# Attention beside a mixture of experts on eight cores: first expert and router in plain fp32, other places in PSUM and other steps for v, the gates and the maxima

## The chip, the cores and the metric

The kernel runs on the 8 cores of one Trainium2 chip, the same program on each, with no exchange between them. The metric is the device time in microseconds (us) of the slowest core. Smaller is better.

## What is computed

A layer norm feeds an attention and a mixture of experts, both from the same normed input, and both are added to the input.

```python
xn = layernorm(x)                                   # x: 4 x 1024 x 128
q = xn @ Wq.T; kv = xn @ Wkv_down.T                 # 8 heads of 32; latent 64
k = kv @ Wk_up.T; v = kv @ Wv_up.T
attn = softmax(q k^T / sqrt(32)) v                  # all 1024 keys, per head
probs = softmax(xn @ router_w + router_b)           # 9 columns: 8 experts and "same"
gates = probs where among the top 2, else 0
y_e = gelu(xn @ w1[e]) @ w2[e]                      # e = 0..7, 128 -> 512 -> 128
out = x + attn @ Wo.T + sum_e gates[e] y_e + gates[8] xn
```

## The kernel before

**Work split.** Each core takes one half (512 tokens, W) of one batch entry's 1024 tokens (T). It computes keys and values of all 1024 tokens, and queries, router and experts of its own 512. All eight experts are computed for every token and weighted by the gates.

**Numbers.** A matmul on plain fp32 operands is issued as two recorded passes. Where the kernel can, it writes an operand as the sum of a high part in fp32r and a low part (`low`: whole minus high), and multiplies low x high, high x high, high x low (`split3`, three matmuls, lines L194 to L196). The high part is a cast on ScalarE, the low part a subtraction on VectorE or GpSimd.

**Head.** SyncE and ScalarE issue the loads: x in three pieces (`x_in`), `kvw` (the kv weights), `const` (Wq, Wo, router), the experts `w_f` in order (L210). VectorE takes the moments (`moments`, L433), ScalarE the square root (`deviations`), VectorE the reciprocal and the norm; TensorE transposes x (`turn_x`) into PSUM, ScalarE casts `xhi` from it, VectorE makes `xlo`. TensorE multiplies the two kv weights into one (L651). `warm_up` issues matmuls that nothing reads.

**Steps.** The middle of the kernel is one loop over steps s = 0..35, written out on each engine in its own program order. In step s TensorE does `up(s)` (a quarter of one expert's first layer, four per expert), then the units that `AT_STEP` puts there, then `down(s - 4)` (a quarter of the second layer, accumulated in bank 2 or 3, `DOWN`). ScalarE does the gelu of every quarter (`hf`, and `h_hi` for quarters 0 and 1, which go through `split3`; quarters 2 and 3 and their weights are plain fp32, L689). Units are: q; the transposes of the other half ("other"); k for each group of 4 heads (g); v; the gates' transpose; 16 units of maxima (`max`: four small matmuls of high parts into banks 4 to 7, L748, then `reduce_max` over them on VectorE, L527); and the turn of the maxima (L758). Each unit that reads a bank counts up `aux_read`, and `READ` gives the order of the reads. q, k and v use the banks 4 to 7 in pairs (`PAIR`), so the first maxima wait for the second v.

**Gates.** The router (L657) runs behind q; `route` picks the top two on VectorE in steps 2 to 4; the gates are transposed, written to DRAM (L234) and broadcast to all partitions in three DMAs (`gbc`, L238). VectorE multiplies each expert's output by its gates (`gate(e)`, L551) from step 10 on, four steps apart; GpSimd adds it to `acc` (L277).

**SyncE's queue.** After the loads SyncE issues, in this order: 12 copies of q's parts into `qst` (L228) after q's read; the gates; their broadcast; 12 copies into `kst`; 12 and 12 for group 1; and one row of maxima per group (L245). A queue issues in program order: what waits holds up what is behind it.

**Attention.** 16 blocks i (2 groups x 8 blocks of 128 keys). TensorE does the scores of four heads (L774) into four banks, ScalarE the exponentials in three instructions (`ST`: heads 0 and 1 together, 2, 3; L413), TensorE the product with v (L797), two blocks behind. VectorE adds up the blocks (`add_up`, L607). The last matmuls with `ones` (L811) give the denominators; VectorE transposes them (L579), inverts, and scales (L599); the projection (L817) and one addition (L622) end the kernel.

Of the kernel before, what the change touches and what calls it, by code (L numbers as in the profile page):

```python
# [19 lines left out]
WARM_UPS = (12, 2)  # L20
# [12 lines left out]

UP = (0, 1)
DOWN = (2, 3)
AUX = 4
PAIR = {("q",): 4, ("k", 0): 6, ("k", 1): 4, ("v", 0): 6, ("v", 1): 4}
WKV_BANK = 7
ST = ((0, (0, 1)), (4, (2,)), (5, (3,)))
# [10 lines left out]

def maxima(g):

    return [("max", g, qt, kh) for qt in range(OT) for kh in range(2)]
# [3 lines left out]
READ = ([("q",), ("k", 0), ("k", 1), ("gates",)] + maxima(0) + maxima(1)[:1] + [("turn", 0)] + maxima(1)[1:]  # L57
        + [("turn", 1)])
# [5 lines left out]
AT_STEP[22] = [("turn", 0)]  # L64
TURN_1_AT = 1
FIRST_SCORES = {S + 1: (0,), S + 3: (1, 2)}
GATE_CHUNK = 2
ROUTE = {2: "probabilities", 3: "first", 4: "second"}
# [7 lines left out]
def build(nc, x_d, xT_d, w_d, kvw_d, const_d, out_d):  # L76
    gates_d = nc.dram_tensor("gates_d", (E1 * OT, 128), fp32, kind="Internal").ap()
    ctx = ExitStack()
    with ctx:
# [9 lines left out]
        warm = sb("warm", [128, 4])  # L89
# [17 lines left out]

        with ExitStack() as part:
# [10 lines left out]

            same = x[:, OT:TT, :].rearrange("p t d -> p (t d)")  # L120
# [4 lines left out]
            kvw = sb("kvw", [R, D + 2 * H * HD], at=part)  # L125
# [4 lines left out]
            rw_hi = sb("rw_hi", [D, RWP], f32r, part)  # L130
            rw_lo = sb("rw_lo", [D, RWP], f32r, part)
# [22 lines left out]
        ones_set, eps_set, zeroed, ident_set, rank_set, rw_zeroed = (  # L154
            sem("ones_set"), sem("eps_set"), sem("zeroed"), sem("ident_set"), sem("rank_set"), sem("rw_zeroed"))
        ones_in = sem("ones_in")
        chain = sem("chain")
        var_set, std_set, recip_set, xn_set = sem("var_set"), sem("std_set"), sem("recip_set"), sem("xn_set")
        xn_act, x_turned, xhi_set, xlo_set = sem("xn_act"), sem("x_turned"), sem("xhi_set"), sem("xlo_set")
        wkv_done, wkv_hi_set, wkv_split = sem("wkv_done"), sem("wkv_hi_set"), sem("wkv_split")  # L160
        small_hi_set, rw_split, wq_split = sem("small_hi_set"), sem("rw_split"), sem("wq_split")
# [8 lines left out]
        turn_ready, gatesT_ready = sem("turn_ready"), sem("gatesT_ready")  # L170
# [16 lines left out]
        def sums_upto(i):  # L187

            g, c = divmod(i, KC)
            return LAST_SUMMED[0] * g + max(c, 1)  # L190
# [6 lines left out]

        X_PIECES = ((slice(0, W // 2), DOWN[0], slice(0, W // 2)), (slice(W // 2, W), DOWN[1], slice(0, W // 2)),
# [7 lines left out]
        def _(sp):  # L206
            xv = x_d.rearrange("(t p) d -> p t d", p=128)

# [3 lines left out]
            sp.dma_start(x[:, 0:2, :], xv[:, 0:2, :]).then_inc(x_in[0], 16)  # L212
            sp.dma_start(kvw[:, :], kvw_d).then_inc(kvw_in, 16)
            sp.dma_start(x[:, OT:TT, :], xv[:, OT:TT, :]).then_inc(x_in[2], 16)
            load_expert(0)
# [4 lines left out]
            load_expert(2)  # L220
# [22 lines left out]
            for g in range(G):  # L243
                sp.wait_ge(aux_read, count(("turn", g)))
# [7 lines left out]
        def _(pool):  # L252
# [10 lines left out]
            def split_w1(e):  # L263
                pool.wait_ge(w1_hi_set, e + 1)
                low(w1_lo[:, e % 2, :], w_f[:, e, 0:F], w1_hi[:, e % 2, :]).then_inc(w1_split, 1)

            def split_w2(e):
                pool.wait_ge(w2_hi_set, e + 1)
# [10 lines left out]
            pool.wait_ge(small_hi_set, 1)  # L279
            low(wq_lo[:, :], const[:, 0:QW], wq_hi[:, :]).then_inc(wq_split, 1)  # L280
            split_w1(0)
            for e in range(E):
                if e + 1 < E:
                    split_w1(e + 1)
                split_w2(e)
# [340 lines left out]
        def _(pe):  # L626
# [151 lines left out]
            for s in range(S + FC):  # L778
# [4 lines left out]
                if s == 0:  # L783
                    up(s)
# [95 lines left out]
```

## Time and profile before

| what | value |
|---|---|
| time, median of 2 runs | 137.5 us (137.48 to 137.52) |
| profiled execution, its own time | 136.36 us |
| span of its slowest core (core 4) | 134.1 us |
| spans of the 8 cores | 131.6 to 134.1 us |
| TensorE busy, share of the span | 120.7 us, 90% |
| VectorE busy | 101.2 us, 75% |
| ScalarE busy | 79.8 us, 59% |
| GpSimd busy | 43.8 us, 33% |

The span runs from a core's first instruction to its last. The time of the execution is a little longer, because of what lies around the spans. In the views, PE is TensorE (PEld its weight loads), DVE VectorE, ACT ScalarE, POOL GpSimd, SP SyncE, and a q behind a name the queue of its DMAs. Lines like L527 are lines of the kernel before. A line such as "x2" joins neighbours of one kind: two for one fp32 matmul.

### The profile page before, as it was taken

Reading aid. Unit: us, or ns where it says so; the run is one execution under the profiler, and the core shown is the slowest. Engines: PE = TensorE matmul, PEld = TensorE weight load, DVE = VectorE, ACT = ScalarE, POOL = GpSimd, SP = SyncE. Lnnn points to the kernel's source line nnn. Section 1 sums busy time; section 2 is a strip of 40 time slices with the busy share of each in tenths; the row PEclk is TensorE's granted clock in tenths of the full one; section 3 lists DMA queues with packets and bytes.
Section 4 is the critical chain, followed back from the end, with each engine's and each line's share of the span. In section 5 each row is a group of like instructions: output and inputs, shape, how many; then the busy total and the mean of one; then the engine's idle time right before and its main releaser. Section 6 shows DMA issues by size and latency. Waiting matters only on the chain.

```text
span 134.1 us, 1664 instructions; the slowest of 8 cores (131.6 to 134.1 us)
## 1 busy us (share of the span) xinstructions
PE 120.7 (90%) x575; PEld 68.9 (51%) x575; DVE 101.2 (75%) x125; ACT 79.8 (59%) x135; POOL 43.8 (33%) x43
## 2 busy tenths in 40 slices
PE   6879999999898999799789998699999999999572
PEld 6718975887454655456346564363434332443130
DVE  0652554698668969897776969893999989999882
ACT  4233798695282556428256275149999996979200
POOL 2021209063057675894815539416000000000000
PEclk9975557999999999999999999999999999999999
DMA  4899996310048999549900000000000000000002
GB/s 91 162 282 320 341 347 193 91 42 0 6 84 182 428 271 258 132 99 210 205 17 0 0 0 0 0 0 7 0 0 0 0 0 5 0 0 2 0 0 78
DMA packets 5815, 12.92 MB, mean 96 GB/s; under 512 B 1132, under 2 KB 2544, under 8 KB 5680
## 3 DMA queue, kind: packets, MB, share of 16 engines
q1 hardware_dynamic: 5248, 12.29, 32.8%
q10 hardware_dynamic: 560, 0.53, 1.9%
q8 instruction: 4, 0.07, 0.2%
q14 instruction: 3, 0.02, 0.1%
HBM read 7.78 MB, written 0.28 MB: 60 GB/s over the span
## 4 chain that ended last, share of the span: by engine, by line
PE 58%; DVE 25%; ACT 5%; DMA 5%; issue 4%; SPq 0%; DVEq 0%
DVE sums L607 10%; PE psum L689 9%; PE psum L194 9%; DVE halfmax L527 9%; PE psum L196 8%; PE psum L195 8%; PE psum L774 7%; PE psum L797 6%; PE psum L748 5%; DMA kvw<-kvw_dram 5%; ACT P L413 2%; PE psum L651 1%; PE psum L704 1%; DVE denT L579 1%; ACT L358 1%
## 5 line engine op out<-in xcount | busy, mean ns | idle before, releaser
L527 DVE TENSOR_REDUCE halfmax<-psum 128x4 f32<-128x2048 f32 x16 | 36.7, 2292 | 10.0 <-PE psum L748 10.0
L413 ACT ACTIVATE P<-psum 128x512 f32<-128x512 f32 (+1 forms) x48 | 32.9, 740 | 7.6 <-PE psum L774 6.7
L388 ACT ACTIVATE hf<-psum 128x512 f32<-128x512 f32 x32 | 19.2, 599 | 14.1 <-PE psum L196 13.9
L261 POOL TENSOR_TENSOR w_lo<-w_f,w_hi 128x512 fp32r<-128x512 f32 (+1 forms) x16 | 16.1, 1010 | 31.7 <-ACT w_hi L330 26.2
L607 DVE TENSOR_TENSOR sums<-sums,P 128x2048 f32<-128x2048 f32 x11 | 25.2, 2290 | 1.0
L774 PE MATMUL psum<-qst,kst 97*128 97x512 f32 x64 | 20.7, 433 | 0.3 <-ACT P L413 0.3
L194 PE MATMUL psum<-xhi,w_lo 128*128 128x512 f32 x32 | 19.3, 602 | 0.0
L774 PEld LDWEIGHTS psum<-qst,kst 97*128 97x128 f32 x64 | 11.0, 188 | 15.9 <-ACT P L413 14.2
L797 PE MATMUL psum<-P,v 128*32 128x512 f32 x128 | 17.0, 604 | 0.0
L689 PE MATMUL psum<-hf,w_f 128*128 128x512 f32 x32 | 17.0, 618 | 0.0
L387 ACT ACTIVATE h_hi<-psum 128x512 fp32r<-128x512 f32 x16 | 9.6, 600 | 11.3 <-PE psum L196 11.3
L277 POOL TENSOR_TENSOR acc<-acc,yg 128x512 f32<-128x512 f32 x8 | 12.6, 1572 | 10.2 <-DVE yg L551 9.9
L195 PE MATMUL psum<-xhi,w_hi 128*128 128x512 f32 x32 | 13.4, 419 | 0.0
L196 PE MATMUL psum<-xlo,w_hi 128*128 128x512 f32 x32 | 13.4, 418 | 0.0
L748 PE MATMUL psum<-k_hi,q_hi 32*128 32x512 f32 x64 | 8.1, 495 | 4.5 <-DVE halfmax L527 4.0
L261 POOL TENSOR_TENSOR h_lo<-hf,h_hi 128x512 fp32r<-128x512 f32 x8 | 10.2, 1281 | 0.0
L194 PEld LDWEIGHTS psum<-xhi,w_lo 128*128 128x128 f32 x32 | 6.5, 204 | 4.7 <-issue 2.4
L195 PEld LDWEIGHTS psum<-xhi,w_hi 128*128 128x128 f32 x32 | 6.6, 207 | 3.9 <-issue 3.1
L748 PEld LDWEIGHTS psum<-k_hi,q_hi 32*128 32x128 f32 x64 | 3.1, 181 | 10.7 <-DVE halfmax L527 6.2
L194 PE MATMUL psum<-h_hi,w_lo 128*128 128x512 f32 x16 | 7.6, 474 | 0.0
L196 PEld LDWEIGHTS psum<-xlo,w_hi 128*128 128x128 f32 x32 | 6.5, 204 | 1.6
L330 ACT CAST w_hi<-w_f 128x512 fp32r<-128x512 f32 x8 | 5.0, 621 | 3.8 <-DMA w_f<-w_dram 3.8
(119 smaller groups left out, 153.1 us busy)
## 6 DMA issues: line engine op xcount, KB each, us to landing
w_f<-w_dram SPq DMA_DIRECT2D x8, 512.0 KB, 10.3
kst<-k_hi SPq DMA_DIRECT2D x16, 128.0 KB, 5.8
qst<-q_hi SPq DMA_DIRECT2D x16, 64.0 KB, 2.6
gbc<-gates_d SPq DMA_DIRECT2D x1, 1024.0 KB, 12.2
kst<-k_lo SPq DMA_DIRECT2D x8, 128.0 KB, 5.8
gbc<-gates_d SPq DMA_DIRECT2D x1, 768.0 KB, 9.3
qst<-q_lo SPq DMA_DIRECT2D x8, 64.0 KB, 2.5
gbc<-gates_d SPq DMA_DIRECT2D x1, 512.0 KB, 7.0
```

The source lines that it names most:

```text
L194: nc.tensor.matmul(out, w_lo, m_hi, start=start, stop=False)
L195: nc.tensor.matmul(out, w_hi, m_hi, start=False, stop=False)
L196: return nc.tensor.matmul(out, w_hi, m_lo, start=False, stop=stop)
L261: return nc.gpsimd.tensor_tensor(out, whole, high.bitcast(fp32), ALU.subtract)
L388: nc.scalar.activation(hf[:, e % 2, c, :], src, ACT.Gelu).then_inc(gelu_done, 1)
L413: nc.scalar.activation(P[i % PB][:, heads[0]:heads[0] + n, :], psum[:, bank:bank + n, :], ACT.Exp, scale=SCALE).then_inc(exp_done, 1)
L527: nc.vector.reduce_max(halfmax[:, g, kh, :, qt], psum[:, AUX:AUX + HG, :], AX.X).then_inc(aux_read, 1)
L607: nc.vector.tensor_tensor(sums[:, g], (P[(i - 1) % PB] if c == 1 else sums[:, g])[:, :, :], P[i % PB][:, :, :], ALU.add).then_inc(dve_sums, 1)
L689: last = nc.tensor.matmul(out, w_f[:, e, F + 128 * c:F + 128 * c + 128], hf[:, e % 2, c, :], start=c == 0, stop=c == FC - 1)
L748: last = nc.tensor.matmul(psum[:, AUX + h, :], q_hi[rows, g, 128 * qt:128 * qt + 128], k_hi[rows, g, W * kh:W * kh + W], start=True, stop= ...
L774: last = nc.tensor.matmul(psum[:, bank + j, :], kst[:, g, h, 128 * c:128 * c + 128], qst[:, g, h, :], start=True, stop=True)
L797: last = nc.tensor.matmul(psum[rows, PS_O[g], :], v[:, c, 128 * g + HD * h:128 * g + HD * h + HD], P[i % PB][:, h, :], start=c == 0, stop= ...
```

## The change

- **Expert 0 in plain fp32.** Its four up matmuls and four down matmuls use `w_f` and a whole transposed x (`xf`, cast from PSUM by ScalarE) with no split; its two halves are loaded by two DMAs (`w_in[0]`, `w2_first`). Its casts, subtractions and `h_hi` go.
- **Router in fp32**, four matmuls from `xf` into bank 6, and ahead of up(0), up(1) and q in TensorE's order.
- **Norm.** 1/sqrt is exp(-0.5 ln) on ScalarE, in the table set of the exponential. Table loads are written out: three.
- **Splits of x and Wq.** `xhi` of the own half is a copy on VectorE, `xlo` a subtraction from `xf`; `wq_hi` is made by GpSimd. `same` becomes `xf` times its gate.
- **Loads.** x is taken with neighbouring rows in one partition; the order of the loads and their queues change.
- **v** in four quarters of 256 keys at steps 7, 11, 15 and 19, in the `DOWN` bank that is not in use; **gates** (step 6) and **turned maxima** in bank 3 likewise. Quarters 1 to 3 wait for `yg_done`.
- **Maxima** at steps 6 to 33, 1.5 or 2 steps apart; x.5 means after the down of that step.
- **SyncE** waits for k's second read, not q's, before the copies into `qst`.
- **Exponentials** two heads at a time, twice per block. **The last sum** in two halves.

```diff
-ST = ((0, (0, 1)), (4, (2,)), (5, (3,)))
+ST = ((0, (0, 1)), (4, (2, 3)))
...
-AT_STEP = {0: [("q",)], 1: [("other",)], 3: [("k", 0)], 4: [("k", 1)], 5: [("v", 0)], 6: [("v", 1)], 7: [("gates",)]}
-MAX_STEPS = (7, 9, 10, 12, 14, 16, 17, 19, 21, 23, 24, 26, 28, 30, 31, 33)
+AT_STEP = {2: [("other",)], 3: [("k", 0)], 4: [("k", 1)], 6: [("gates",)], 7: [("v", 0)], 11: [("v", 1)],
+           15: [("v", 2)], 19: [("v", 3)], 23: [("turn", 0)]}
+MAX_STEPS = (6, 8, 9.5, 11.5, 13, 15, 17, 18.5, 20.5, 22.5, 24, 26, 28, 29.5, 31.5, 33)
...
-ROUTE = {2: "probabilities", 3: "first", 4: "second"}
+ROUTE = {2: "first", 3: "second"}
...
+            sp.dma_start(x[:, 0:2, :], own[0]).then_inc(x_in[0], 16)
+            sp.dma_start(const[:, :], const_d).then_inc(const_in, 16)
+            sp.dma_start(kvw, kvw_d).then_inc(kvw_in, 16)
+            sp.dma_start(w_f[:, 0, 0:F], w_d[0][:, 0:F]).then_inc(w_in[0], 16)
+            sp.dma_start(w_f[:, 0, F:2 * F], w_d[0][:, F:2 * F]).then_inc(w2_first, 16)
             load_expert(1)
+            load_expert(2)
...
-            sp.wait_ge(aux_read, count(("q",)))
+            sp.wait_ge(aux_read, count(("k", 1)))
             stack(qst, (q_hi, q_lo), 0, (0, 0, 1))
-            sp.wait_ge(aux_read, count(("gates",)))
+            sp.wait_ge(gatesT_set, 1)
             sp.dma_start(gates_d, gatesT[:, :]).then_inc(gates_out, 16)
...
+                nc.scalar.activation(rstd[:, tiles], mv[:, tiles, 1], ACT.Ln, bias=eps[:, 0:1]).then_inc(log_set, 1)
+                act.wait_ge(log_set, half + 1)
+                nc.scalar.activation(rstd[:, tiles], rstd[:, tiles], ACT.Exp, scale=-0.5).then_inc(rstd_set, 1)
...
+            whole_x(0)
+            whole_x(1)
+            inverse_deviations(1)
+
+            act.wait_ge(shifted, 1)
+            nc.scalar.activation(prob[:, :, :], prob[:, :, :], ACT.Exp).then_inc(exped, 1)
+            nc.scalar.preload_act_table_set("gelu_and_others")
...
+                before = P[(i - 1) % PB] if c == 1 else sums[:, g]
+                for cols in HALF if (g, c) == (G - 1, LAST_SUMMED[G - 1]) else (slice(0, W),):
+                    nc.vector.tensor_tensor(sums[:, g, :, cols], before[:, :, cols], P[i % PB][:, :, cols],
+                                            ALU.add).then_inc(dve_sums, 1)
...
+                pe.wait_ge(const_in, 16)
                 for t in range(OT):
+                    pe.wait_ge(xf_set, t // 2 + 1)
+                    last = nc.tensor.matmul(psum[:, LOGITS_BANK, RWP * t:RWP * t + E1], xf[:, 128 * t:128 * t + 128],
+                                            const[:, QW + WOW:QW + WOW + E1], start=True, stop=True)
...
+                if e == 0:
+                    nc.tensor.matmul(psum[:, UP[s % 2], :], w_f[:, 0, w], xf[:, :], start=True,
+                                     stop=True).then_inc(up_done, 1)
+                    return
...
+                    if g == 0:
+                        pe.wait_ge(gatesT_set, 1)
+                    else:
+                        pe.wait_ge(yg_done, g)
                     w = slice(H * HD, 2 * H * HD)
+                    for t in range(2):
+                        cols = slice(128 * (2 * g + t), 128 * (2 * g + t) + 128)
+                        last = split3(psum[:, DOWN[(g + 1) % 2], 256 * t:256 * t + 256], xhi[:, cols], xlo[:, cols],
+                                      wkv_hi[:, w], wkv_lo[:, w])
```

## Rows read from the trace of the kernel before

**Rows 1.** Cores: span and mean granted TensorE clock.

```profile
core 0: 133.7 us, clock 0.984
...
core 4: 134.1 us, clock 0.949
```

**Rows 2.** Windows of core 4: stretch, its length, busy time per engine, clock, DMA.

```profile
40.00:50.00 10.00, 9.22 (x39) 5.61 (x40) 8.02 (x6) 4.76 (x9) 7.58 (x7) 1.00 0.96 288
...
70.00:80.00 10.00, 10.00 (x43) 6.41 (x44) 8.06 (x5) 5.37 (x11) 4.92 (x4) 1.00 0.00 0
```

**Rows 3.** Timeline, VectorE of core 4: start, time, operation, count, idle before it.

```profile
34.83 2.29 DVE L527 TENSOR_REDUCE halfmax<-psum 128x4 f32<-128x2048 f32 x1 [0.70 <-PE psum L748]
...
43.55 0.68 DVE L551 TENSOR_TENSOR yg<-psum,gbc 128x512 f32<-128x512 f32 x1
...
86.86 2.29 DVE L527 TENSOR_REDUCE halfmax<-psum 128x4 f32<-128x2048 f32 x1 [0.61 <-PE psum L748]
...
93.16 2.29 DVE L607 TENSOR_TENSOR sums<-P 128x2048 f32<-128x2048 f32 x1 [0.95 <-ACT P L413]
```

**Rows 4.** Chain that ended last, core 4: start, time, piece.

```profile
43.03 0.86 PE psum L689 x2
...
43.88 0.23 PE psum L194
...
44.58 0.43 PE psum L748 x2
...
86.30 0.50 PE psum L748 x2
```

**Rows 5.** Timeline, SyncE's queue of core 4.

```profile
18.67 1.22 SPq L228 DMA_DIRECT2D qst<-q_hi  x2
...
26.47 0.59 SPq L228 DMA_DIRECT2D qst<-q_lo  x1
...
34.16 0.39 SPq L234 DMA_DIRECT2D gates_d<-gatesT  x1
...
35.52 1.31 SPq L238 DMA_DIRECT2D gbc<-gates_d  x3
```

**Rows 6.** Source line L238 (the broadcast of the gates), core 4, then core 5.

```profile
DMA to landing us min/median/max: 7.0/9.3/12.2
...
DMA to landing us min/median/max: 4.3/7.6/12.4
```

**Rows 7.** Timeline, ScalarE and VectorE of core 1.

```profile
11.79 0.62 ACT L330 CAST w_hi<-w_f 128x512 fp32r<-128x512 f32 x1 [4.06 <-DMA w_f<-w_dram]
...
15.64 1.28 ACT L358 ACT_TABLE_LOAD   x1
...
17.05 0.58 ACT L387 ACTIVATE h_hi<-psum 128x512 fp32r<-128x512 f32 x1
...
27.35 1.22 DVE L455 TENSOR_TENSOR k_lo<-psum,k_hi 128x1024 fp32r<-128x1024 f32 x1
```

**Rows 8.** Windows of core 0: stretch, length, busy time per engine, clock, DMA.

```profile
12.00:14.00 2.00, 0.62 (x6) 0.53 (x5) 1.06 (x2) 1.93 (x4) 1.25 (x1) 1.00 1.04 313
...
20.00:22.00 2.00, 1.91 (x4) 1.09 (x5) 1.32 (x2) 1.69 (x4) 1.99 (x3) 0.53 0.79 249
```

**Rows 9.** Timeline, TensorE: the product of line L651 on core 1, then core 4.

```profile
7.01 1.12 PE L651 MATMUL psum<-kvw 64*128 64x512 f32 x2
...
8.21 1.95 PE L651 MATMUL psum<-kvw 64*128 64x512 f32 x2 [0.86 <-DMA kvw<-kvw_dram]
```

**Rows 10.** Timeline, VectorE of core 4, the end.

```profile
127.72 0.45 DVE L579 STREAM_TRANSPOSE denT<-psum 128x256 f32<-128x256 f32 x1 [0.76 <-PE psum L811]
```

**Rows 11.** Groups by shape, core 4: line, shapes, count, busy us, mean ns.

```profile
L413 ACT ACTIVATE P<-psum 128x512 f32<-128x512 f32 x32 | 18.9, 597 | 1.8 <-PE psum L774 0.9
...
L413 ACT ACTIVATE P<-psum 128x1024 f32<-128x1024 f32 x16 | 16.4, 1026 | 5.8 <-PE psum L774 5.8
...
L485 DVE TENSOR_TENSOR prob<-prob,top 128x36 f32<-128x36 f32 x1 | 0.2, 196 | 0.0
```

More of the change, by code:

```diff
@@ L106, in build @@
         yg = sb("yg", [D, 2, W])
+        kvw = yg[0:R, :, :].rearrange("p a w -> p (a w)")[:, 0:D + 2 * H * HD]
         with ExitStack() as part:
@@ L118, in build @@
             x = sb("x", [128, TT, D], at=part)
-            same = x[:, OT:TT, :].rearrange("p t d -> p (t d)")
+            xf = sb("xf", [D, W], at=part)
             stats = sb("stats", [128, TT, 6], at=part)
@@ L196, in split3 @@
             return nc.tensor.matmul(out, w_hi, m_lo, start=False, stop=stop)
+        own = [x_d[W // 2 * j:W // 2 * j + W // 2].rearrange("(p t) d -> p t d", p=128) for j in range(2)]
         X_PIECES = ((slice(0, W // 2), DOWN[0], slice(0, W // 2)), (slice(W // 2, W), DOWN[1], slice(0, W // 2)),
@@ L390, in gelu @@
                     high_w1(e + 1)
-                if c == 1:
+                if c == 1 and e:
                     high_w2(e)
-            for s in range(S + FC):
-                if 0 < s < S:
+            gelu(0)
+            act.wait_ge(wkv_done, 1)
+            nc.scalar.copy(wkv_hi[:, :], psum[:, WKV_BANK, :]).then_inc(wkv_hi_set, 1)
+            gelu(1)
+            unit("q")
+            for s in range(2, S + FC):
+                if s < S:
                     gelu(s)
-                for u in AT_STEP.get(s, ()):
+                for u in AT_STEP.get(s, []) + AT_STEP.get(s + 0.5, []):
                     unit(*u)
-                if s == 0:
-                    gelu(s)
-            nc.scalar.activation(warm[:, 3:4], ones[:, 0:1], ACT.Exp)
+            nc.scalar.preload_act_table_set("natural_log_exp_and_others")
             for i in range(G * KC):
@@ L442, in moments @@
                 last.then_inc(var_set, 1)
-            def invert_deviations(half):
-                span = slice(OT * half, OT * half + OT)
-                dve.wait_ge(std_set, half + 1)
-                link(nc.vector.reciprocal(rstd[:, span], rstd[:, span]))
             def norm(tiles):
@@ L552, in gate @@
                                         ALU.mult).then_inc(yg_done, 1)
-            for s in range(S + FC):
+            shift_logits()
+            low_x(0)
+            low_x(1)
+            dve.wait_ge(rstd_set, 2)
+            norm(range(OT, TT))
+            dve.wait_ge(wkv_hi_set, 1)
+            low(wkv_lo[:, :], psum[:, WKV_BANK, :], wkv_hi[:, :]).then_inc(wkv_split, 1)
+            dve.wait_ge(exped, 1)
+            link(nc.vector.reduce_sum(top[:, :], prob[:, :, :], AX.X))
+            link(nc.vector.reciprocal(top[:, :], top[:, :]))
+            link(nc.vector.tensor_tensor(prob[:, :, :], prob[:, :, :], bc, ALU.mult))
+            unit("q")
+            for s in range(2, S + FC):
                 e, c = divmod(s, FC)
-                if s == 0:
-                    shift_logits()
-                    dve.wait_ge(wkv_hi_set, 1)
-                    low(wkv_lo[:, :], psum[:, WKV_BANK, :], wkv_hi[:, :]).then_inc(wkv_split, 1)
                 for u in AT_STEP.get(s, ()):
@@ L563, in _ @@
                     gate(e - 2)
-                if 0 < s <= S and SPLIT.get((s - 1) % FC) == "dve":
+                if s <= S and split_of(*divmod(s - 1, FC)) == "dve":
                     low_h(s - 1)
@@ L567, in _ @@
                     route(ROUTE[s])
+                for u in AT_STEP.get(s + 0.5, ()):
+                    unit(*u)
             gate(E - 1)
@@ L776, in scores @@
                 last.then_inc(st_ready, 1)
-            for s in range(S + FC):
-                if 0 < s < S:
+            router()
+            up(0)
+            up(1)
+            unit("q")
+            for s in range(2, S + FC):
+                if s < S:
                     up(s)
@@ L820, in _ @@
             for i in range(G * KC):
-                for part in range(NS):
-                    if i >= 2 and part == NS - 1:
-                        values(i - 2)
-                    if i:
+                if i:
+                    for part in range(NS):
                         scores(i, part)
+                if i >= 2:
+                    values(i - 2)
                 if i == TURN_1_AT:
@@ L829, in _ @@
                 if i == KC + 2:
-                    wait_read(("turn", 1))
+                    pe.wait_ge(maxT_set, 2)
                     denominators(0, KC - 1, PS_D[0][0], slice(0, W), True, True)
```

229 lines of the change are left out of this document (95 added, 134 removed).

## The prediction

> **What bounds the kernel now.** I read the cores first. Every core runs the same program, and the slowest, core 4, has the lowest clock [rows 1]. The reader is to see that its span of 134.1 us is the one that counts. The profiled execution took 136.36 us, 2.26 more than that span and 0.8% under the median of 137.5 us. My sum is made against the execution and then scaled by 137.5/136.36.
>
> The windows come second. Between 40 and 80 us TensorE is busy 9.2 of 10 us and then all 10, VectorE 8.0 [rows 2]. The two are nearly balanced there: who waits is a question of order. VectorE's timeline gives the fixed points [rows 3]: first reduction of maxima 34.83, first gate product 43.55, last reduction 86.86, first sum of exponentials 93.16. From the last matmuls of maxima (86.30 in the chain) to the end of the span it is 47.8 us [rows 1, 4].
>
> The queue of SyncE comes third, because one thing in this change sits there. The twelve copies of `qst` are issued from 18.67 to 27.06, 8.4 us; the gates leave at 34.16, their broadcast is issued at 35.52 (1.36 us later), and its first part needs 7.0 us to land on core 4, 4.3 us on core 5 [rows 5, 6]. So it is there by 42.5, and the gate product that reads it runs at 43.55: the broadcast is one microsecond from being waited for.
>
> **The head: first expert, router, norms.** On core 1, where the clock is full, ScalarE waits for the first expert until 11.79, then goes through casts, a table load, q's copy, the router's exponential and a second load, and starts its first gelu at 17.05; from there to the end of the last `k_lo` (28.57) it is 11.5 us [rows 7]. After the change nothing ahead of the gelu waits for expert 0's split, and Ln and Exp share one table. The chain is now: product of `kvw` (start 7.0 to 8.2, 1.1 us at the full clock, 2.0 at half [rows 9]), the small router matmuls and three VectorE steps and an exponential of about 0.2 each [rows 11], which I put at 1.8 us together, and one load of 1.28. From 8.2 that is 12.4. Between first gelu and the last `k_lo` the casts of `wkv_hi` and `q_hi` come in (1.5 us) and two gelus and one cast of expert 0 go (1.4 us): a draw, since ScalarE sets the pace in this stretch. The k units are read by 12.4 + 11.5 = 23.9; with 0.4 us for the second landing (expert 1, which ScalarE now needs earlier) I take 24.3, against 28.6. Lower end 22.5 (`kvw` at 7.0), upper end 27.3 (the half clock, among the rivals).
>
> What the fp32 form costs TensorE lies in this stretch: a full matmul is two passes, 0.86 us, against three of 0.23, 0.70 [rows 4]; six of them, 1.0 us, all beside ScalarE's work.
>
> **The queue.** Now SyncE waits for the second k read before it issues the twelve `qst` copies, and only then does it come to the gates. Before, it began with q's read, 11 us ahead of the k read. The gates themselves are ready at about 25, and wait behind the copies: 24.3 + 0.1 + 8.1 (8.4 on core 4; I take a little less because the weights are then nearly in) = 32.5, + 1.4 = 33.9, + 6.8 to land = 40.7. With 4.3 to land it would be 38.2 [rows 5, 6].
>
> When is it asked for? The first matmuls of maxima start at about 24.8 (step 6). A step without maxima is an up of 0.70 and a down of 0.70 or 0.86 [rows 4], 1.48; from step 6 to 10 that is four of them, three maxima at 0.5 and a v quarter at 0.7 (six matmuls of half the columns, 0.12 each: an estimate from the 0.23): 8.1 us on TensorE, and VectorE's three reductions (2.29 + 0.61 to the next [rows 3]) end about 10 us after 24.8. So the gate product is asked for at 35 and stands until 40.7. Behind it on VectorE stand `h_lo` and all further maxima; on TensorE the v quarter of step 11 waits for it, and behind that everything. The 4.3 us that the head gains, and the tenths of the new order, are held up here: 43.55 becomes 40.7.
>
> **From the gate product to the last maxima.** Before: 43.55 to 86.30, 42.75 us. Counting from the chain [rows 4], 20 ups (14.0), 21 downs (16.3), 12 maxima (5.6) and the turn (0.3) from 43.88 on make 36.2; 0.2 us to refill after each of 13 interruptions makes 38.8; the other 3.6 us are waits for reductions where two maxima stand in neighbouring steps. After: gate 0.65, v quarter 0.7, down 0.86, maxima 0.5 = 2.7; then the same ups and downs with 11 maxima (5.2), two v quarters (1.4), the turn (0.3) and 14 refills (2.8) = 40.0; and 1.2 us of waits at the last two maxima, where 1.5 steps are less than VectorE's 2.29 + 0.61 and the gate between. Together 43.9. The even order saves 2.4 us of waits, the v quarters that now lie here, and the restart, cost 3.5. So the stretch is 1.1 us longer.
>
> **The clock.** TensorE stands idle for some 5 us before 40.7. On core 0 it was busy 0.62 of 2 us from 12 on, with more gaps after, and from 20 to 22 it ran at 0.53 of its clock, that is at 1.2 instead of 2.4 GHz [rows 8]. One such stretch costs 1 to 1.7 us of TensorE's time where TensorE sets the pace; I take 1.5 (ends 0 and 1.7). The Trainium skill (TensorE: Matmul & The Clock Gate, Part 1) says that the throttled state is the default and activity releases it; by that rule the wait itself brings a slow restart, and without it the sum would be 1.5 lower.
>
> **The tail.** The exponentials by pairs are 2 x 1.03 us per block instead of 1.03 + 2 x 0.60 [rows 11]: 0.17 us less on ScalarE, which neither TensorE nor VectorE waits for at the end: nothing. The last sum in halves lets the denominators' matmuls, 0.75 us of VectorE's waiting [rows 10], run beside the second half: 0.75 less an estimated 0.15 for one more instruction = 0.6 gained (ends 0 and 0.75). So the last stretch is 47.8 - 0.6 = 47.2.
>
> **The sum** for a core with the slow landing: 40.7 + 43.9 + 47.2 + 1.5 = 133.3, against 133.7 on core 0. Core 4, throttled in the head, is 0.4 above that: 133.7 against 134.1. The execution would take 136.0, on the scale of the median 137.1 us: no difference to speak of. The range of this case alone is 135.3 to 138.7 (landing 1.5 us sooner, k read 1.5 later).
>
> **Rivals.** *The wait is shorter* (faster). If on every core the k read comes at 24.3 or earlier and the broadcast lands in 4.3 us, as on core 5, the gate product is at 38.2; the sum is 2.5 lower, 134.6 us; k at 22.5 makes it 132.8. It decides as soon as gate product on all cores is ahead of 39. Core 4's 7.0 us speaks against it. *No wait at all*: had the queue another order than I read, the product would stand at 35 and the end near 126 + 2.3, 129.4 us; the source speaks against it.
>
> *The head runs at half the clock* (slower). On core 4 the product of `kvw` took 1.95 instead of 1.12 us [rows 9]; in fp32 every pass then costs 0.43. Product +0.8, router +0.8, two ups +1.7: the k read comes 3 us later (27.3), the gate product at 43.7, and with 1.7 for the restart the end is 136.5, 139.9 us on the scale. It takes one core of eight, and core 4 was throttled there. It decides once that core stays low through both ups. Against the full price: the second landing and ScalarE hide part of it, so that core 4 loses less than the whole.
>
> *The pairs run in lockstep* (the change does not do what it says). A pair of scores may start only when the pair before has been read; if TensorE so loses 0.2 us in each of 8 blocks before VectorE's sums become the limit, the end is 1.6 later: 138.7 us.
>
> **How the numbers follow.** The wait on the broadcast as summed: 0.45, 137.1 us. Shorter wait 0.22, 134.6. No wait 0.05, 129.4. Half clock in the head 0.18, 139.9. Lockstep 0.10, 138.7. About 2% is what a measurement of this kernel can tell from no change: under 134.75 or over 140.25. More than half of "shorter wait", all of "no wait" and a little of the forecast's edge make faster 0.20; the upper half of the half clock makes slower 0.11; within 2% 0.69. The range leaves out "no wait" and the far ends: 133.7 to 140.2.
>
> **What would show it.** In the profile of the changed kernel: the last `k_lo` ends near 24.3; SyncE issues `gates_d` near 32.5, 7 us after `gatesT` is written; VectorE has its longest idle time before the first `yg`, ended by a DMA, and `yg` starts at 40 to 41; TensorE's clock drops behind it; `halfmax` follows in even steps; the first sum starts about 6.3 us after the last reduction begins; the wait before the last transposes is gone. It is wrong if the first `yg` finds its gates there, or if v's quarters cost TensorE less than 0.7.

## The result, and the profile after

The changed kernel takes 143.2 us (median of 11 runs, 142.24 to 151.31) against 137.33 us of the kernel before on the same chips (10 runs, 136.52 to 138.38): a ratio of 1.0429 with a 95% interval of 1.0385 to 1.0473. It is slower by 4.3%, outside the forecast's range and on the other side of it. In some executions the cores of one die or of both show a lower clock and the time is 6 to 9% longer (151.31 us here, 141 to 149 us in the experiments, three of the six with the old loads); the times and ratios below leave these out.

The profiled execution took 144.21 us. Its cores, to be read beside [rows 1]:

```profile
core 1: 134.4 us, clock 0.971
core 2: 135.3 us, clock 0.957
...
core 5: 142.1 us, clock 0.914
```

Before, the eight spans lay within 2.5 us of each other; now they lie within 7.7, and nearly in the order of the clock. The profiled execution is 1.0 us slower than the median. Core 5 is the slowest. The page of the changed kernel (that core) shows its TensorE clock in 40 slices, and the chain that ended last, by engine and by line:

```profile
PEclk9965589999995559999999999999689999999999
...
PE 50%; DVE 23%; DMA 11%; SPq 5%; ACT 5%; issue 4%; DVEq 0%; ACTq 0%
DVE sums L612 10%; PE psum L706 8%; PE psum L788 7%; PE psum L203 7%; PE psum L815 5%; PE psum L205 5%; PE psum L204 5%; DMA yg<-kvw_dram 5%; SPq L238 5%; DMA gbc<-gates_d 5%; PE psum L766 4%; DVE halfmax L521 3%; ACT P L415 3%; PE psum L679 3%; DVE k_lo L449 2%
```

The reader is to see three dips of the clock (slices 3 to 6, 13 to 15, 29 and 30; a slice is 3.55 us; a digit 5 is half of the clock) and three new entries in the chain: the load of `kvw`, SyncE's issue of the `qst` copies (L238) and the broadcast of the gates. SyncE's queue on core 5, beside [rows 5]:

```profile
30.22 1.28 SPq L238 DMA_DIRECT2D qst<-q_hi  x2
...
37.10 0.57 SPq L238 DMA_DIRECT2D qst<-q_lo  x1
37.72 0.64 SPq L244 DMA_DIRECT2D gates_d<-gatesT  x1
39.42 1.30 SPq L248 DMA_DIRECT2D gbc<-gates_d  x3
```

And VectorE of the same core, beside [rows 3] (start, time, line, operation, idle time before it and what ended it):

```profile
38.15 2.29 DVE L521 TENSOR_REDUCE halfmax<-psum 128x4 f32<-128x2048 f32 x1 [0.61 <-PE psum L766]
46.32 0.69 DVE L544 TENSOR_TENSOR yg<-psum,gbc 128x512 f32<-128x512 f32 x1 [5.88 <-DMA gbc<-gates_d]
```

The chain can be followed. The second k unit is read at 30.20; twelve copies go out; the gates leave at 37.72, the broadcast at 39.42, and it lands 6.9 us later. The first gate product has waited 5.88 us for it. On all eight cores that product waits, by 3.5 to 6.1 us, and starts at 39.6 to 46.3; before it started at 41.0 to 43.6 and waited on none. What TensorE does meanwhile is in its timeline:

```profile
9.06 2.07 PE L657 MATMUL psum<-yg 64*128 64x512 f32 x2 [1.63 <-DMA yg<-kvw_dram]
...
40.15 0.40 PE L205 MATMUL psum<-xlo,w_hi 128*128 128x512 f32 x1
47.07 0.58 PE L203 MATMUL psum<-wkv_hi,xlo 128*128 128x256 f32 x1 [6.52 <-DVE yg L544]
```

and in the windows of core 5 (stretch, length, busy time of PE, PEld, DVE, ACT, POOL, granted clock, DMA share, GB/s):

```profile
8.00:12.00 4.00, 2.94 (x7) 1.44 (x7) 1.63 (x10) 0.50 (x2) 0.96 (x2) 0.55 1.07 339
12.00:16.00 4.00, 4.00 (x12) 2.45 (x11) 2.28 (x9) 1.89 (x3) 0.00 (x0) 0.50 0.92 310
16.00:20.00 4.00, 4.00 (x11) 2.49 (x10) 1.16 (x4) 2.48 (x5) 1.28 (x1) 0.67 1.00 368
...
42.00:46.00 4.00, 0.00 (x0) 0.00 (x0) 0.00 (x0) 0.00 (x0) 0.00 (x0) 0.57 1.03 162
...
48.00:50.00 2.00, 2.00 (x6) 0.85 (x4) 0.00 (x0) 0.59 (x1) 0.75 (x1) 0.50 1.02 431
...
52.00:56.00 4.00, 4.00 (x18) 2.80 (x18) 2.79 (x2) 2.88 (x6) 1.56 (x2) 0.90 1.04 256
```

From 42 to 46 us no engine works at all. TensorE then runs at half of its 2.4 GHz until about 53. The same happened in the head: a wait of 1.63 us for `kvw`, and half the clock from about 8.5 to 18.5 us, where the first fp32 products of expert 0 lie.

Five points of each core's timeline cut its span into pieces; these are the pieces on which everything below rests (us):

| piece | before, all cores | after, all cores |
|---|---|---|
| start of product of `kvw` | 7.0 to 8.2 | 7.6 to 9.3 |
| start of the last `k_lo` | 26.4 to 28.9 | 23.9 to 29.1 |
| first gate product | 41.0 to 43.6 | 39.6 to 46.3 |
| from it to the last reduction of maxima | 43.3 | 45.8 to 46.9 |
| last reduction to first sum | 6.3 | 6.4 or 6.5 on four cores, 8.0 or 8.1 on four |
| first sum to first sum of the second group | 17.0 | 18.0 (core 5: 19.3) |
| from there to the end | 24.0 | 23.2 |

### The profile page after: what moved, and what is told of

It reads as the page before. It is cut to its first block, busy times and chain, and to the rows that moved or that the text cites. A ratio compares the mean times of both kernels' runs of the same rounds, so it can differ in the third digit from the quotient of the medians.

```text
span 142.1 us, 1612 instructions; the slowest of 8 cores (134.4 to 142.1 us)
## 1 busy us (share of the span) xinstructions
PE 124.1 (87%) x563; PEld 66.8 (47%) x563; DVE 98.0 (69%) x122; ACT 74.7 (53%) x112; POOL 39.8 (28%) x40
## 4 chain that ended last, share of the span: by engine, by line
PE 50%; DVE 23%; DMA 11%; SPq 5%; ACT 5%; issue 4%; DVEq 0%; ACTq 0%
DVE sums L612 10%; PE psum L706 8%; PE psum L788 7%; PE psum L203 7%; PE psum L815 5%; PE psum L205 5%; PE psum L204 5%; DMA yg<-kvw_dram 5%; SPq L238 5%; DMA gbc<-gates_d 5%; PE psum L766 4%; DVE halfmax L521 3%; ACT P L415 3%; PE psum L679 3%; DVE k_lo L449 2%
## 5 line engine op out<-in xcount | busy, mean ns | idle before, releaser
L415 ACT ACTIVATE P<-psum 128x1024 f32<-128x1024 f32 x32 | 31.0, 1022 | 12.0 <-PE psum L788 12.0
L612 DVE TENSOR_TENSOR sums<-sums,P 128x2048 f32<-128x2048 f32 (+1 forms) x12 | 25.3, 2112 | 2.0 <-ACT P L415 1.2
L271 POOL TENSOR_TENSOR w_lo<-w_f,w_hi 128x512 fp32r<-128x512 f32 (+1 forms) x14 | 14.1, 1011 | 38.9 <-ACT w_hi L338 34.0
L706 PE MATMUL psum<-hf,w_f 128*128 128x512 f32 x36 | 19.4, 626 | 0.0
L815 PE MATMUL psum<-P,v 128*32 128x512 f32 x128 | 17.5, 625 | 0.0
L203 PE MATMUL psum<-xhi,w_lo 128*128 128x512 f32 x28 | 16.8, 601 | 0.0
L205 PE MATMUL psum<-xlo,w_hi 128*128 128x512 f32 x28 | 11.3, 404 | 0.0
L204 PE MATMUL psum<-xhi,w_hi 128*128 128x512 f32 x28 | 11.2, 401 | 0.0
L544 DVE TENSOR_TENSOR yg<-psum,gbc 128x512 f32<-128x512 f32 x8 | 5.4, 684 | 5.9 <-DMA gbc<-gates_d 5.9
L203 PE MATMUL psum<-wkv_hi,xlo 128*128 128x256 f32 x8 | 2.8, 350 | 6.5 <-DVE yg L544 6.5
L706 PEld LDWEIGHTS psum<-hf,w_f 128*128 128x128 f32 x36 | 6.5, 196 | 2.2 <-issue 1.2
```

The costliest lines, as they stand in the source:

```text
L203: nc.tensor.matmul(out, w_lo, m_hi, start=start, stop=False)
L204: nc.tensor.matmul(out, w_hi, m_hi, start=False, stop=False)
L205: return nc.tensor.matmul(out, w_hi, m_lo, start=False, stop=stop)
L271: return nc.gpsimd.tensor_tensor(out, whole, high.bitcast(fp32), ALU.subtract)
L415: nc.scalar.activation(P[i % PB][:, heads[0]:heads[0] + n, :], psum[:, bank:bank + n, :], ACT.Exp, scale=SCALE).then_inc(exp_done, 1)
L612: nc.vector.tensor_tensor(sums[:, g, :, cols], before[:, :, cols], P[i % PB][:, :, cols], ALU.add).then_inc(dve_sums, 1)
```

## The experiments

All kernels stand beside runs of the kernel before on the same chip (medians 136.5, 136.5 and 137.0 us in the three sets of four, so that a ratio compares two kernels better than their times do). My first theory was that the moved wait of SyncE costs what the profile shows and more than the sum had, because of the clock; the rivals were the head, the pairs, and the new order of units.

**The wait alone, taken back.** The changed kernel, with SyncE waiting for q's read as before:

```diff
-            sp.wait_ge(aux_read, count(("k", 1)))
+            sp.wait_ge(aux_read, count(("q",)))
             stack(qst, (q_hi, q_lo), 0, (0, 0, 1))
```

> The changed kernel with one wait put back: SyncE issues the copies into qst after q's read, as before the change, and so comes to the gates as soon as they are transposed. Theory A (the queue): the first gate product of the changed kernel waited 5.9 us for the broadcast and TensorE 6.5 us behind it, at half clock afterwards. Both go: the gate product stands 10 us behind the first maxima, 36 to 41 by core, no idle time in front of it ended by a DMA, and the kernel takes 6 to 9 us less than the changed one, 134 to 137. Rival B (the head at half clock is what costs): the wait only moves to another place, the kernel stays within 2 us of 143. Rival C (the v quarters and the new order of maxima cost more than they save): 139 to 141, with the gate product early and the stretch behind it still over 93 us.

Measured: 135.01 us, ratio 0.987 (0.9802 to 0.9938). The first gate product waits on no core (34.9 to 40.4), the piece behind it is 44.4 to 44.5 us on all eight, with a granted clock of 1.00 from 40 to 55 us. VectorE of core 2:

```profile
37.11 2.29 DVE L521 TENSOR_REDUCE halfmax<-psum 128x4 f32<-128x2048 f32 x1 [0.61 <-PE psum L766]
39.32 0.68 DVE L544 TENSOR_TENSOR yg<-psum,gbc 128x512 f32<-128x512 f32 x1
```

The product follows the reduction with no wait. So this one line costs 8.2 us by the two medians and 7.7 by the ratios (1.0429 less 0.987), the whole loss and more. What stays is the half clock in the head on seven cores, and one in the last downs on three.

**The wait alone, put into the kernel before.**

```diff
-            sp.wait_ge(aux_read, count(("q",)))
+            sp.wait_ge(aux_read, count(("k", 1)))
             stack(qst, (q_hi, q_lo), 0, (0, 0, 1))
```

> The kernel before, with nothing but SyncE's wait moved from q's read to the second k read. Theory A: the copies start near 29 to 30 instead of 17 to 19, the gates leave near 37.5 to 38.5 instead of 33 to 34, the broadcast lands near 44 to 46, and the gate product, before at 41 to 43.5, waits for it: 3 to 4 us longer, 140 to 141.5. A rival that the wait in itself is harmless, because the broadcast was asked for late, gives 137.3 plus or minus 0.7.

Measured: 138.34 us, ratio 1.0125 (1.0051 to 1.0199). On core 4:

```profile
46.19 0.69 DVE L551 TENSOR_TENSOR yg<-psum,gbc 128x512 f32<-128x512 f32 x1 [2.02 <-DMA gbc<-gates_d]
```

The product waits 0.9 to 2.2 us on six cores and the clock from 40 to 55 us stays at 1.00. The same line costs 1.7 us here and 7.7 there: in the kernel before, the product isn't asked for ahead of 42.6 on the cores that wait (35 to 41 in the changed one), TensorE itself stands still for 0.3 to 1.6 us instead of 4.2 to 6.7, and the clock isn't lost. My expectation of more was wrong, since it took the wait's length for a property of the line.

**Order or copies?** The wait for k is kept, but put behind the gates and their broadcast:

```diff
-            sp.wait_ge(aux_read, count(("k", 1)))
-            stack(qst, (q_hi, q_lo), 0, (0, 0, 1))
             sp.wait_ge(gatesT_set, 1)
...
+            sp.wait_ge(aux_read, count(("k", 1)))
+            stack(qst, (q_hi, q_lo), 0, (0, 0, 1))
             stack(kst, (k_hi, k_lo), 0, (0, 1, 0))
```

> The changed kernel, with SyncE's wait for the second k read kept, but put behind the gates and their broadcast, so that these leave as soon as the gates are turned. If what costs is what stands ahead of the gates in the queue (twelve copies of 8.4 us), the gates leave at 25 to 30.5, the broadcast lands at 33.5 to 38.9, the gate product (wanted at 35 to 40) waits under 1.5 us on any core and TensorE's granted clock stays at 1.00 behind it: 134.5 to 136.5 us. If the copies themselves, wherever they stand in the queue, slow the stretch from 30 to 45 us (their traffic beside the broadcast), or if the clock falls for another reason, the first product waits 3 us or more and the time stays above 140.

Measured: 134.67 us, ratio 0.9777 (0.9683 to 0.9871), no wait before the first product on any core, 44.4 to 44.5 us behind it. SyncE's queue on core 2:

```profile
29.29 0.39 SPq L242 DMA_DIRECT2D gates_d<-gatesT  x1
30.66 1.88 SPq L246 DMA_DIRECT2D gbc<-gates_d  x3
32.58 1.45 SPq L238 DMA_DIRECT2D qst<-q_hi  x2
...
40.94 0.59 SPq L238 DMA_DIRECT2D qst<-q_lo  x1
```

The copies are as late as in the changed kernel or later, and the time is that of q's wait (135.01). It is their place ahead of the gates that costs, each 0.6 us of issue.

**The loads of the head in their old order** (on the first of these kernels, and by itself on the changed kernel):

```diff
-            sp.dma_start(const[:, :], const_d).then_inc(const_in, 16)
             sp.dma_start(kvw, kvw_d).then_inc(kvw_in, 16)
+            sp.dma_start(x[:, OT:TT, :], x_d[W:T].rearrange("(p t) d -> p t d", p=128)).then_inc(x_in[2], 16)
...
-            act.dma_start(x[:, OT:TT, :], x_d[W:T].rearrange("(p t) d -> p t d", p=128)).then_inc(x_in[2], 16)
+            act.dma_start(const[:, :], const_d).then_inc(const_in, 16)
```

> The kernel of the first run of this series, with the order and queues of the loads as before the change: kvw ahead of the other half of x on SyncE's queue, const on ScalarE's. The product of kvw started at 9.06 on the slowest core of the changed kernel, behind 1.6 us of idle TensorE, against 7.0 to 8.2 before the change. If that late start is what throws the clock to its lower level in the head, more cores keep the full clock up to 15 us, the last k_lo ends 1 to 3 us sooner and the kernel is 1 to 3 us faster than the first of the series. If the two-pass matmuls or the gaps elsewhere do it, the product starts sooner but the clock falls all the same, and the gain is under 1 us.

Measured: 132.12 to 132.85 us, ratio 0.9685 (0.9599 to 0.9771). The product of `kvw` starts at 7.1 to 8.4 and takes 1.12 us everywhere; the last `k_lo` starts at 23.6 to 26.9. By the ratios that is 2.5 us less than with the new order of loads.

> The changed kernel with the loads of the head in their old order and queues, SyncE's wait for k kept. It gives back the start of the head that the prediction used (product of kvw at 7.1 to 8.4, 1.12 us). If the prediction's sum was right but for the k read, then with k_lo starting at 23.6 to 26.9 the gates leave after another 8.5 us, and the first gate product runs 17.2 us after the start of the last k_lo, at 41 to 44.2, the slowest core sets 139.5 to 141.0 us. If the wait costs by itself more than the sum has it, 142 or more; if a core with k at 24 set the time, 137.

Measured: 139.61, 140.09 and 141.98 us; the ratio of the first two is 1.0216 (1.0128 to 1.0304). This is the test of my sum, for it has the head that the sum assumed, and these two lie where the sum with the measured k read puts them. Core 5, its queue and its product:

```profile
34.11 0.64 SPq L244 DMA_DIRECT2D gates_d<-gatesT  x1
35.82 1.29 SPq L248 DMA_DIRECT2D gbc<-gates_d  x3
```

```profile
41.95 0.69 DVE L544 TENSOR_TENSOR yg<-psum,gbc 128x512 f32<-128x512 f32 x1 [5.24 <-DMA gbc<-gates_d]
```

Between the end of the k read (26.44) and the broadcast's issue lie 9.4 us, where the prediction had 9.6; it landed 6.0 us later. With a good head the first product starts at 38.0 to 42.0, around the 40.7 of the sum, and the kernel is still 2% slower than before: the head's lateness is not the whole miss. On core 5, whose span of 138.0 us is the longest, 4.7 us are left over the 133.3 of the sum: 1.3 in the product's start, 0.8 in the stretch behind it and 2.6 in the tail.

**The head's clock without the loads.** Five warming matmuls ahead of the wait for `kvw` (their product is read by nobody), first with q's wait, then with k's:

```diff
+            warm_up(5)
             pe.wait_ge(kvw_in, 16)
```

> The kernel with only SyncE's wait put back, and five more warm-up matmuls ahead of the wait for kvw, in TensorE's idle time there; the loads stay in their new order, so kvw still lands late. If idle time before a late kvw is what takes the clock down in the head, more cores keep the full clock from 8 to 20 us (granted clock over 0.85 where it was 0.72 or less on seven cores), the last k_lo ends 1 to 3 us sooner and the kernel takes 132.5 to 134 instead of 135.0. If the late landing itself costs the time and the clock follows the work behind it, clock and time stay.

Measured: 133.47 us, ratio 0.9771 (0.971 to 0.9832). Core 5 from 8 to 20 us, first without the filling, then with it:

```profile
8.00:20.00 12.00, 10.55 (x30) 6.40 (x30) 5.62 (x24) 5.78 (x11) 2.41 (x3) 0.72 1.01 340
```

```profile
8.00:20.00 12.00, 10.20 (x43) 6.21 (x42) 7.42 (x29) 6.83 (x13) 1.96 (x2) 1.00 0.99 330
```

More matmuls in less busy time, and the last `k_lo` starts at 24.6 to 26.2 instead of 23.5 to 29.0, though the product of `kvw` still starts at 8.3 to 9.2 (7.2 to 9.5 without the filling). From that product to the last `k_lo` it is now 16.3 to 17.4 us on all cores, where it was 18.6 to 19.7 on the seven with the low clock. A late landing is handed on as it is; what the half clock adds to it, 1.2 to 3.4 us, is what the filling takes away.

> The changed kernel with five warming matmuls ahead of the wait for kvw, SyncE's wait for k kept. TensorE's granted clock from 8 to 20 us is above 0.86 on all cores; k_lo starts at 24.6 to 26.2, the first gate product at 41.8 to 43.4 on every core, so 2.9 us earlier on the slowest (46.32): 140.0 us, and the cores within 1.5 us of each other but for landings. If the late head was of no consequence because the slowest core is made by the landing of the broadcast, the time stays at 143.

Measured: 141.24 us, ratio 1.0319 (1.0235 to 1.0404). The head is as expected (clock 0.86 to 1.00, last `k_lo` 24.3 to 26.2), the rest isn't: the product starts at 39.4 to 44.5, wider than I gave, because the broadcast lands 4.4 to 7.3 us after its issue whatever the head does. The time missed my figure by 1.2 us. Equalising the cores' heads doesn't equalise the wait.

**The exponentials in three instructions**, with the old order of scores and values, on the kernel with q's wait:

```diff
-ST = ((0, (0, 1)), (4, (2, 3)))
+ST = ((0, (0, 1)), (4, (2,)), (5, (3,)))
-FIRST_SCORES = {S + 1: (0,), S + 3: (1,)}
+FIRST_SCORES = {S + 1: (0,), S + 3: (1, 2)}
...
-                if i:
-                    for part in range(NS):
-                        scores(i, part)
-                if i >= 2:
-                    values(i - 2)
+                for part in range(NS):
+                    if i >= 2 and part == NS - 1:
+                        values(i - 2)
+                    if i:
+                        scores(i, part)
```

> The kernel of the first run of this series, with the exponentials in three instructions and TensorE's order of scores and values as before the change. In the changed kernel the first sum of the second group starts 18.0 us behind the first sum, before the change 17.0. If the pairs' lockstep costs that, this run has 17.0 again and is 1.0 us faster (0.7%) than the first of the series. If it comes from a lower clock or from elsewhere, the distance stays 18.

Measured: 134.05 us, ratio 0.9812 (0.974 to 0.9884). ScalarE of core 1, first with pairs, then with three:

```profile
98.71 1.94 ACT L415 ACTIVATE P<-psum 128x1024 f32<-128x1024 f32 x2 [0.44 <-PE psum L788]
100.83 1.94 ACT L415 ACTIVATE P<-psum 128x1024 f32<-128x1024 f32 x2 [0.18 <-PE psum L788]
```

```profile
94.88 11.19 ACT L415 ACTIVATE P<-psum 128x512 f32<-128x512 f32 x16
```

The pairs save busy time and lose it again in waits for their scores, some 0.3 us a block; with three there is no gap. VectorE, which has the sums, is 0.3 us late at the second group with three and 1.3 us with pairs:

```profile
109.69 2.29 DVE L612 TENSOR_TENSOR sums<-P 128x2048 f32<-128x2048 f32 x1 [1.32 <-ACT P L415]
```

```profile
104.64 2.29 DVE L612 TENSOR_TENSOR sums<-P 128x2048 f32<-128x2048 f32 x1 [0.31 <-ACT P L415]
```

On all eight cores the piece between the first sums of the two groups is 17.0 instead of 18.0: the pairs, with the order of scores and values that came with them, cost 1.0 us. The times alone (0.8 us by the ratios, with overlapping intervals) would not show it.

**The last sum in halves, alone on the kernel before.**

```diff
-                nc.vector.tensor_tensor(sums[:, g], (P[(i - 1) % PB] if c == 1 else sums[:, g])[:, :, :],
-                                        P[i % PB][:, :, :], ALU.add).then_inc(dve_sums, 1)
+                before = P[(i - 1) % PB] if c == 1 else sums[:, g]
+                for cols in HALF if (g, c) == (G - 1, LAST_SUMMED[G - 1]) else (slice(0, W),):
+                    nc.vector.tensor_tensor(sums[:, g, :, cols], before[:, :, cols], P[i % PB][:, :, cols],
+                                            ALU.add).then_inc(dve_sums, 1)
...
-                    pe.wait_ge(dve_sums, sums_upto(KC * g + c))
+                    pe.wait_ge(dve_sums, sums_upto(KC * g + c, cols.start // (W // 2)))
```

> The kernel before with nothing but the last sum in two halves. From the first sum of the second group to the end it was 24.0 us before and 23.2 in the changed kernel. If the halves alone do it: 23.2 here, 0.8 us faster than before (ratio 0.994). If the changed order of scores and values or the wait that was dropped ahead of the denominators does it, the stretch stays near 24.0.

Measured: 136.08 us, ratio 0.9958 (0.9913 to 1.0004). The last piece is 23.1 to 23.4 us against 24.0, and the wait of [rows 10] is gone. That it gains some 0.8 us is read from the profile; the timing alone would not settle it.

**What the change has to give.** Q's wait, old loads and three exponentials together:

> The changed kernel with three parts as before the change: SyncE's wait on q's read, the order and queues of the loads, and the exponentials in three instructions. If the three findings add up (the second run of loads gave a ratio of 0.969 with pairs; three instructions gave 1.0 us by the distance of the two first sums), the ratio is 0.960 to 0.965, 131 to 132 us, 17.0 us between the first sums and 23.2 behind them. If the gains share one cause, it stays at 0.969.

Measured: 130.88 us, ratio 0.9586 (0.9514 to 0.9658). It beats both kernels. Its last `k_lo` starts at 23.5 to 25.1, the first product at 34.8 to 36.5. On six of its cores 7.7 to 8.0 us lie between the last reduction and the first sum instead of 6.3. TensorE's stop ahead of the last maxima on core 4, and the windows behind it:

```profile
80.43 0.51 PE L766 MATMUL psum<-k_hi,q_hi 32*128 32x512 f32 x4 [1.56 <-DVE halfmax L521]
```

```profile
80.00:82.00 2.00, 1.57 (x9) 1.15 (x10) 1.38 (x2) 0.00 (x0) 0.00 (x0) 0.99 0.00 0
82.00:84.00 2.00, 2.00 (x5) 0.87 (x4) 1.97 (x3) 1.02 (x1) 0.00 (x0) 0.50 0.00 0
84.00:86.00 2.00, 2.00 (x5) 1.02 (x4) 0.39 (x2) 0.03 (x1) 1.26 (x1) 0.66 0.00 0
```

Half the clock again, behind the stop of TensorE before the last unit of maxima. The stop is 1.5 to 1.6 us on all eight cores, and on two of them the clock stayed full. So I filled that stop:

```diff
+                    if (kind, g, qt, kh) == LAST_MAX[1]:
+                        pe.wait_ge(gelu_done, S)
+                        warm_up(6)
                     pe.wait_ge(aux_read, count(("max", g, qt, kh)) - 1)
```

> The kernel of this series with the three parts put back, and six warm-up matmuls in front of the last matmuls of maxima, where TensorE waits 1.6 us for VectorE. On half of the cores of the changed kernel the first sum started 8.0 us behind the last reduction instead of 6.4, with TensorE at half clock in the downs between. If the waits for the last two reductions take the clock down, all cores now show 6.3 to 6.5 and the kernel is 0.5 to 1.5 us faster than the one without the filler. If the clock falls for another reason, some cores still show 8.

Measured: 130.36 us, ratio 0.9574 (0.9491 to 0.9656). The same core:

```profile
82.00:84.00 2.00, 2.00 (x7) 0.94 (x5) 1.82 (x4) 1.13 (x3) 0.71 (x1) 1.00 0.00 0
84.00:86.00 2.00, 1.69 (x6) 0.77 (x6) 0.28 (x1) 2.00 (x4) 1.85 (x2) 1.00 0.00 0
```

The piece is 6.3 us on all eight cores, and the slowest span falls from 129.1 to 127.3. In the times of whole executions it isn't to be told from the version without it.

**The even order of the maxima.** The last kernel, with the units of maxima in the steps of before:

```diff
-MAX_STEPS = (6, 8, 9.5, 11.5, 13, 15, 17, 18.5, 20.5, 22.5, 24, 26, 28, 29.5, 31.5, 33)
+MAX_STEPS = (7, 9, 10, 12, 14, 16, 17, 19, 21, 23, 24, 26, 28, 30, 31, 33)
```

> The best version so far (131.1 us: q's wait, old loads, exponentials in three, both fillings), with the sixteen maxima in the steps of the kernel before. If the even order saves the 2.4 us that the prediction put on it, the stretch from the first gate product to the last reduction and the start of that stretch together come 2.4 us later: 133.5 us. If VectorE's rate alone sets the stretch (16 x 2.9 us of reductions and products between them), the order of the steps changes under 0.5 us: 131.0 to 131.6.

Measured: 133.6 us, ratio 0.9759 (0.9699 to 0.9819), by the ratios 2.5 us more. VectorE's reductions on core 3 between 35 and 84 us, with the old steps and with the even ones (count, busy time and mean, idle time before them):

```profile
L521 DVE TENSOR_REDUCE halfmax<-psum 128x4 f32<-128x2048 f32 x13 | 29.8, 2293 | 12.1 <-PE psum L769 12.1
```

```profile
L521 DVE TENSOR_REDUCE halfmax<-psum 128x4 f32<-128x2048 f32 x14 | 32.1, 2292 | 9.5 <-PE psum L769 9.5
```

One reduction more in the same stretch and 2.6 us less waiting. From the first product to the last reduction it is 47.7 us with the old steps and 44.5 with the even ones.

## Why the prediction was wrong

**The mechanism was foreseen.** The moved wait puts twelve issues ahead of the gates, the product waits for a DMA, the clock drops behind it, and the end comes later. Taking the line back gives some 8 us. What failed is the sizes, above all the k read, and the way the cases were put together. On core 5 the sum had its end at 133.3 and the span was 142.1: 8.8 us, in three terms (5.6 in the product's start, 0.9 in the stretch behind it, 2.3 in the tail).

**First, the k read: 24.3 forecast, 30.2 measured (5.9 us).** The sum took `kvw` at 8.2 and 1.12 us from the trace of before; the new load queues brought it at 9.06, and TensorE, idle for 1.63 us, was at half its clock: 2.07 us. The first gelu, forecast at 12.4, starts at 15.63. It isn't only that. On core 2, where the clock from 8 to 20 us was full, the first gelu is near where I put it, at 12.20, yet the k read ends at 25.1: 12.9 us after it and not 11.5 (11.9 with the 0.4 for the second landing). ScalarE's timeline there says why:

```profile
12.20 0.60 ACT L387 ACTIVATE hf<-psum 128x512 f32<-128x512 f32 x1
...
18.93 1.01 ACT L368 CAST k_hi<-psum 128x1024 fp32r<-128x1024 f32 x1 [2.26 <-PE psum L205]
```

I had written that ScalarE sets the pace here; it waits 2.26 us for TensorE. The fp32 products do not lie beside ScalarE's work at no cost, and at half the clock TensorE is the bound outright (14.6 us on core 5). Counted from the start of the product of `kvw`, the k read ends 17.5 us later on core 2 and 21.1 on core 5. So of the 5.9 us, 0.9 are the later landing, 3.6 the half clock, and 1.4 were missing from the sum at full clock too. The rival "the head runs at half the clock" described this, though with the k read at 27.3, and I gave it 0.18, on the ground of core 4 alone. It was true of six cores (granted clock 0.57 to 0.72 from 8 to 20 us). The trace of before already showed more than core 4: over the same stretch the clock was 0.52 there, 0.72 on core 7 and 0.75 on core 2. Even core 1, on which I took the clock to be full, ran at half of it from 14 to 16 us:

```profile
14.00:16.00 2.00, 2.00 (x5) 1.62 (x6) 1.93 (x8) 1.97 (x5) 0.00 (x0) 0.50 1.00 362
```

That dip ends ahead of the 17.05 from which the 11.5 us are counted, so it isn't in the sum, but it was a sign more that this head loses the clock. Besides, the change had moved the loads that keep TensorE waiting, and I hadn't read their order as a part of it.

**The queue and the landing were sized right.** From k read to the broadcast's issue 9.2 us against 9.6; landing 6.9 against 6.8. With the k read they give 46.3 for the 40.7 forecast.

**Second, the stretch of the maxima.** Counted to the last reduction, the sum had 44.5 and 1.5 for the clock. Without the wait the stretch measures 44.4 to 44.5 on every core with q's wait, as the sum had it. That is in part luck. The even order was put at 2.4 and is worth 3.2 in the stretch (47.7 against 44.5; 2.5 in time), so the v quarters and the restart, put at 3.5, must by this one run have cost some 0.8 more, and the two errors cancel. The restart took 1.4 to 2.4 us, on core 5 2.4, against my upper end of 1.7, which came from the shorter dips of [rows 8]. After a stop of 6.5 us TensorE was at half its clock for about 6 us.

**Third, the tail: 46.6 forecast from the last reduction on, 48.9 measured.** The halves gained 0.8 where I had 0.6. The pairs, put at nothing, cost 1.0: the rival "in lockstep", 0.10 and 1.6 us, was the truer text. And on core 5 the half clock came back under the first scores, 1.3 us; on four others under the last downs, 1.6 us. No step of the prediction had that. It comes in the kernels with the even order, with pairs or without, and is gone where the stop ahead of the last maxima is filled. That stop is 1.5 to 1.6 us on all eight cores of the changed kernel and 1.1 on cores 0 and 4 of the kernel before; that the even order lengthens it is argued, for the run with the old steps has the stop filled.

**The cases were not exclusive.** I priced each rival alone on top of the forecast: 139.9 for the half clock, 138.7 for lockstep. Both were true together, which by my own terms is 136.5 + 1.6 = 138.1 at the end of the span, 141.5 us on the scale, and the range ended at 140.2. What lacks to the span of 142.1 is 4.0 us: product 2.6 later than the 43.7 of that rival, restart 0.7 more, half clock in the tail 1.3, less the 0.6 by which lockstep was priced too high. "Shorter wait" asked for the product ahead of 39 on all cores, and it started on none ahead of 39.5; "no wait" was false too, for no core's product waited under 3.5 us.

**What stays open.** The kernel with old loads and k's wait has a longest span of 138.0 us, the one with the gates first 133.0. On these two cores the product starts 2.7 us later (41.95 against 39.25), the stretch behind it takes 2.3 more (46.8 against 44.5), and the tail, with its half clock, is the same to 0.1. Why the same stop ahead of the last maxima is followed by half the clock on some cores and not on others, and why the broadcast lands in 4.4 us on one core and in 7.3 on another, was not tried.

## What to carry to other kernels

When a wait is moved in a queue, price it by what is issued behind it, and then ask how late its consumer may be: the same line cost 1.7 us in one kernel and 7.7 in the other. When a change shortens work ahead of such a wait and takes matmuls off the head, look for the stops of TensorE that it opens; a few matmuls on constants in a stop are cheap cover (1.4 us in the head; in the tail the gain shows in the profile and not in the times). And add the rivals up: what can be true together belongs in the range together.

## What the hardware showed that I had not expected

One and the same wait costs nothing on top in one kernel and much in the other. Where the first gate product waited 0.9 to 2.2 us, the granted clock from 40 to 55 us was 1.00; where it waited 3.5 to 6.1 us, the clock over the same stretch was 0.66 to 0.89, which cost 1.4 to 2.4 us more. TensorE's own stops were 0.3 to 1.6 us in the first case and 4.2 to 6.7 in the second. The length of one stop doesn't decide it alone: the stop of 1.5 to 1.6 us ahead of the last maxima was followed by half the clock on four cores of the changed kernel and not at once on the other four. The Trainium skill (TensorE: Matmul & The Clock Gate, Part 1) has the throttled state as the default, which activity releases, and the three fillings of this study agree with it: the clock from 8 to 20 us went from 0.72 to 1.00 on core 5 with five more short matmuls. The same section puts the cost of the ramp under 1% of a typical span; here the restart behind the wait is up to 2.4 of 142.1 us, 1.7%, and the slowest core has two other dips of the clock besides.

A copy that nothing waits for yet still holds SyncE's queue: on core 5 the twelve copies into `qst` take 0.57 to 0.64 us each, and the gates behind them leave 7.5 us after the first is issued.
